# A Perceiver layer on one Trainium2 core: another place and another order for the first batch's context rows

**Trace summary.** The page is one execution under the profiler, slowest core; times in us unless marked ns, Lnnn a source line. Parts: engine busy times, 40 slices in busy tenths (PEclk is TensorE's granted clock), DMA queues, the critical chain, the costliest instruction groups (busy, mean ns, idle before and its releaser), DMA issues. The chain is left out here.

```text
span 3247.2 us, 61883 instructions
## 1 busy us (share of the span) xinstructions
PE 3067.8 (94%) x25870; PEld 2681.5 (83%) x25870; DVE 1685.5 (52%) x2791; ACT 1446.7 (45%) x2978; POOL 116.0 (4%) x88
## 2 busy tenths in 40 slices
PE   6899999999999999999999999999979889989997
PEld 5788888888888888888888888888846689979997
DVE  5355655655565556556555655655533665540001
ACT  3355555555555555555555555555532430012111
POOL 0000000000000000000000000000040220100001
PEclk9799999999999999999999999999989855589998
DMA  7311221121122112112211211211170000118661
GB/s 311 111 51 39 75 65 43 39 76 58 39 75 65 45 44 74 54 39 75 65 45 46 76 49 39 75 52 46 33 190 1 17 34 0 58 73 301 249 229 61
DMA packets 234635, 252.87 MB, mean 78 GB/s; under 512 B 22301, under 2 KB 169917, under 8 KB 233908
## 3 DMA queue, kind: packets, MB, share of 16 engines
q1 hardware_dynamic: 232852, 241.46, 23.3%
q0 software_dynamic: 1280, 4.20, 0.4%
q10 hardware_dynamic: 288, 4.19, 0.3%
HBM read 215.09 MB, written 34.70 MB: 77 GB/s over the span
## 5 line engine op out<-in xcount | busy, mean ns | idle before, releaser
L272 PE MATMUL fills<-wv_group,ctxT_hi 128*128 128x256 f32 x4096 | 777.5, 285 | 1.3 <-DVE ctxT_lo L477 0.6
L280 PE MATMUL fills<-ctxT_hi,wk_pairs 128*128 128x512 f32 x2048 | 702.6, 404 | 0.6 <-DVE keys L492 0.6
L272 PEld LDWEIGHTS fills<-wv_group,ctxT_hi 128*128 128x128 f32 x4096 | 644.7, 189 | 23.9 <-issue 20.6
L492 DVE SCALAR_TENSOR_TENSOR keys<-fills,bk,keys 64x512 fp32r<-64x512 f32 x512 | 383.9, 750 | 406.0 <-ACT keys L409 402.3
L272 PE MATMUL fills<-wv_group,ctxT_lo 128*128 128x256 f32 x2048 | 572.1, 279 | 0.0
L409 ACT ACTIVATE keys<-fills,bk 64x512 fp32r<-64x512 f32 x512 | 349.9, 683 | 402.2 <-PE fills L280 399.0
L280 PEld LDWEIGHTS fills<-ctxT_hi,wk_pairs 128*128 128x128 f32 x2048 | 384.8, 188 | 102.2 <-issue 23.8
L280 PE MATMUL fills<-ctxT_lo,wk_pairs 128*128 128x512 f32 x1024 | 400.6, 391 | 0.0
L485 DVE TENSOR_TENSOR values<-fills,values 128x512 fp32r<-128x512 f32 x256 | 176.7, 690 | 416.7 <-ACT values L404 416.7
L272 PEld LDWEIGHTS fills<-wv_group,ctxT_lo 128*128 128x128 f32 x2048 | 386.7, 189 | 0.0
L529 DVE TENSOR_TENSOR probsT<-probsT_ps,probsT 128x512 fp32r<-128x512 f32 x504 | 348.3, 691 | 68.1 <-ACT probsT L441 59.5
(11 more groups left out here) (215 smaller groups left out, 3019.0 us busy)
## 6 DMA issues: line engine op xcount, KB each, us to landing
e_w<-in_L_ffn_W SPq DMA_DIRECT2D x64, 1024.0 KB, 8.8
ctx_stage<-in_ctx SPq DMA_DIRECT2D x128, 256.0 KB, 3.0
wv_group<-wv_split SPq DMA_DIRECT2D x64, 512.0 KB, 4.8
wk_pairs<-wk_split SPq DMA_DIRECT2D x128, 256.0 KB, 3.3
q<-q_split SPq DMA_DIRECT2D x256, 64.0 KB, 2.7
q_split<-p_qb SPq DMA_DIRECT2D x16, 512.0 KB, 3.7
o_parts<-o_half SPq DMA_DIRECT2D x128, 64.0 KB, 1.8
a_ua<-o_parts SPq DMA_DIRECT2D x32, 256.0 KB, 5.2
```

The source lines that it names most:

```text
L272: last = nc.tensor.matmul(pJ[:, bank[0], 256 * k:256 * k + 256], c[:, t, s:s + P], wv[:, w, t, :], start=t + n == 0, stop=t == DT - 1 and ...
L280: last = nc.tensor.matmul(pJ[:, bank[0], :], wk[:, p, w, t, :], c[:, t, 512 * j:512 * j + 512], start=t + n == 0, stop=t == DT - 1 and n == 2)
L492: last = nc.vector.scalar_tensor_tensor(out=keys[lo_rows(j), x, 512 * j:512 * j + 512], in0=pJ[DK * a:DK * a + DK, bk_, :], scalar=bk_sb[h ...
```

**Starting point.**

| | us |
|---|---|
| median of 3 runs | 3251.17 (3250.95 to 3255.56) |
| profiled execution | 3249.1 |
| its span | 3247.2 |
| prepare, up to the last query projection | 0 to 76.17 |
| turns of the first batch's context | 85.63 to 108.94 |
| first group's fills, up to the first head's probabilities | 108.94 to 160 |

**Task.**

```python
q = jnp.einsum('btd,dhk->bthk', query, Wq) + bq      # query = layernorm(x)
k = jnp.einsum('bsd,dhk->bshk', key, Wk) + bk        # key = value = ctx_1024
v = jnp.einsum('bsd,dhk->bshk', value, Wv) + bv
q = q * (1.0 / np.sqrt(DK)).astype(np.float32)
scores = jnp.einsum('bshk,bthk->bhts', k, q)
probs = jax.nn.softmax(scores, axis=-1)
attn = jnp.einsum('bhts,bshk->bthk', probs, v)
out = jnp.einsum('bthk,hkd->btd', attn, Wo) + bo
```

**Modification.** The 16 context tiles of the first batch get a place of their own, `ctx_first`, 32 KB in each partition. It lies where the keys will be written later, and there, during prepare, x (`p_x`, first 16 KB) and the query buffers (`p_qb`, last 16 KB) lie; for this `keys` moves to the right end of SBUF, and so do x, `qb` and the split weights `w_p` (into the place of the turned context).

- SP loads tiles 0 to 7 within prepare, when x is normalised and behind the raw value weights, ahead of the query stores.
- prepare no longer ends with SP's wait for the stores. In the next block SP waits for the stored weights, loads the value weights, waits for the query stores, loads tiles 8 to 15 and then bias, key weights and queries. ACT waits for the stored weights before it writes the first turned rows over them.
- The 16 turns go through the four banks of `pS`. Turns and fills are mixed by two formulas: four turns, a value fill, and then two turns and a value fill in alternation, until the turns are used up.
- The key bias is waited for at the first key fill.

```diff
+    def first_turn(u):
+        return u if u < 4 else u + u // 2 - 1
+
+    def first_fill(m):
+        return min(4 + 3 * m, ST + m)
+
+    FIRST_ORDER = sorted([(first_turn(u), True, u) for u in range(ST)] + [(first_fill(m), False, m) for m in range(16)])
...
-        keys = sb("keys", [P, XG, S], F32R)
+        keys = nc.alloc_sbuf_tensor_at("keys", [P, XG, S], F32R, offset=key_space)
...
+            sp.wait_ge(first.w_out, 64)
+            wv_load(sp, 0)
+            for n in range(4):
+                sp.wait_ge(first.q_out[n], 16 * 4)
+            for u in range(ST // 2, ST):
+                ctx_load(sp, 0, u)
             with nc.allow_non_contiguous_dma(reason="the bias, once"):
...
-            for u in range(NS):
-                ctx_load(sp, 0, u)
-            for u in range(NS, ST):
-                sp.wait_ge(filled, u - NS + 1)
-                ctx_load(sp, 0, u)
-                if u == NS + 1:
-                    wv_load(sp, 0)
             wk_load(sp, 0, 0)
...
+            def first_ctx_fill(u):
+
+                first.wait(pe, u)
+                if u >= 4:
+                    pe.wait_ge(fill_lo, first_turn(u - 4) + 1)
+                for t in range(DT):
+                    last = nc.tensor.transpose(pS[:, 512 * (u % 4) + P * t:512 * (u % 4) + P * t + P],
+                                               first.rows[:, u, P * t:P * t + P], ident[:, :])
+                last.then_inc(filled, 1)
+
+            def first_vk_fill(m):
+
+                i, j = m // 4, m % 4
+                if m == 0:
+                    pe.wait_ge(wv_in, 32)
+                if j == 0 and i >= 2:
+                    pe.wait_ge(wk_in[i - 2], 32)
+                if i < 2:
+                    pe.wait_ge(fill_lo, max(first_turn(2 * m + 1), first_fill(m - 2) if m >= 2 else 0) + 1)
+                    v_fill(0, j, i)
+                else:
+                    pe.wait_ge(fill_lo, first_fill(m - 2) + 1)
+                    k_fill(i - 2, j)
...
+            for _, turn, n in FIRST_ORDER:
+                if turn:
+                    first_ctx_fill(n)
+                    continue
+                if n == 14:
                     score(0, 0)
...
-            act.wait_ge(bias_in, 32)
-            for u in range(ST):
-                fill_hi_ctx(u, u % 2, u)
-            for m in range(16):
-                fill_hi_vk(ST + m, m % 2, 0, m // 4, m % 4)
-                if m == 14:
+            act.wait_ge(first.w_out, 64)
+            for no, turn, n in FIRST_ORDER:
+                if turn:
+                    first_hi_ctx(n)
+                    continue
+                if n == 8:
+                    act.wait_ge(bias_in, 32)
+                fill_hi_vk(no, n % 2, 0, n // 4, n % 4)
+                if n == 14:
...
+class FirstContext:
+
+    def __init__(self, nc, key_space, sem):
+        self.rows = nc.alloc_sbuf_tensor_at("ctx_first", [P, ST, D], F32, offset=key_space)
+        self.landed = [sem("ctx_first0"), sem("ctx_first1"), sem("ctx_first2")]
...
+    def load(self, sp, ctx, u):
+        sp.dma_start(self.rows[:, u, :], ctx[0, P * u:P * u + P, :]).then_inc(self.landed[max(u // 4 - 1, 0)], 16)
+
+    def wait(self, pe, u):
+        pe.wait_ge(self.landed[max(u // 4 - 1, 0)], 64 if u >= ST // 2 else 128)
...
             sp.dma_start(raw[:, 0, :, :], wv.rearrange("(t p) h k -> p t (h k)", p=P)).then_inc(w_in[1], 16)
+            sp.wait_ge(normed, B)
+            for u in range(ST // 2):
+                first.load(sp, ctx, u)
             for n in range(16):
...
-            sp.wait_ge(w_out, 64)
-            for n in range(4):
-                sp.wait_ge(q_out[n], 16 * 4)
-
```

More of the change, by code:

```diff
@@ L56, in add, with cross_attention @@
                                 ALU.add).then_inc(self.added, 1)
-def cross_attention(nc, ctx, wk_split, wv_split, q_split, bk, ident, o_parts, row_scale, shared, early, xo, x_bv, aw, used,
+def cross_attention(nc, ctx, wk_split, wv_split, q_split, bk, ident, o_parts, row_scale, shared, key_space, first, early, xo, x_bv, aw, used,
                     batches=B):
@@ L158, in ctx_load @@
         def ctx_load(sp, b, u):
+            if b == 0:
+                first.load(sp, ctx, u)
+                return
             sp.dma_start(stage[:, u % NS, :], ctx[b, P * u:P * u + P, :]).then_inc(ctx_in[u % NS], 16)
@@ L303, in score @@
                                                PRO + fill_no(16 * g - 16 + 11 + 4 * (i // 2), last) + 1))
-                if h or not first[0]:
+                if h or not fresh[0]:
                     pe.wait_ge(exped, 64 * b + 4 * h)
@@ L338, in weigh @@
                 last.then_inc(weighed, 1)
-            first = [True]
+            fresh = [True]
             def batch(b, last):
@@ L372, in batch @@
                 weigh(b, XH - 1, 3)
-            for u in range(ST):
[L375 to L382, removed]
-            for m in range(16):
-                if m == 14:
+            for _, turn, n in FIRST_ORDER:
[3 more added lines that the diff above has]
+                if n == 14:
                     score(0, 0)
-                    first[0] = False
-                bank[0] = m % 2
-                fill(ST + m, 0, m // 4, m % 4)
+                    fresh[0] = False
+                bank[0] = n % 2
+                first_vk_fill(n)
             for b in range(batches - 1):
@@ L394, in _, with first_hi_ctx @@
         def _(act):
+            def first_hi_ctx(u):
+                act.wait_ge(filled, first_turn(u) + 1)
+                nc.scalar.copy(ctx_hi[:, :, P * u:P * u + P],
+                               pS[:, 512 * (u % 4):512 * (u % 4) + 512].rearrange("p (t s) -> p t s", t=DT)).then_inc(fill_hi, 1)
             def fill_hi_ctx(no, bk_, u):
@@ L548, in _ @@
             dve.sem_inc(scale_out, 16)
[L549 to L553, removed]
+            for no, turn, n in FIRST_ORDER:
+                if turn:
+                    first_lo_ctx(n)
+                    continue
+                if n == 8:
+                    dve.wait_ge(bias_in, 32)
+                if n == 14:
                     maxima(0, 0)
-                fill_lo_vk(ST + m, m % 2, 0, m // 4, m % 4)
+                fill_lo_vk(no, n % 2, 0, n // 4, n % 4)
             for b in range(batches - 1):
@@ L575, in norm_steps, with prepare @@
     step(nc.vector.bn_aggr(mv[:, t, :], stats[:, t, :]))
-def prepare(nc, x, wq, bq, wk, wv, ident, wk_split, wv_split, q_split, used):
+class FirstContext:
+    def __init__(self, nc, key_space, sem):
+        self.rows = nc.alloc_sbuf_tensor_at("ctx_first", [P, ST, D], F32, offset=key_space)
+        self.landed = [sem("ctx_first0"), sem("ctx_first1"), sem("ctx_first2")]
+        self.w_out = sem("p_w_out")
+        self.q_out = [sem(f"p_q_out{n}") for n in range(4)]
+    def load(self, sp, ctx, u):
+        sp.dma_start(self.rows[:, u, :], ctx[0, P * u:P * u + P, :]).then_inc(self.landed[max(u // 4 - 1, 0)], 16)
+    def wait(self, pe, u):
+        pe.wait_ge(self.landed[max(u // 4 - 1, 0)], 64 if u >= ST // 2 else 128)
+def prepare(nc, x, ctx, wq, bq, wk, wv, ident, wk_split, wv_split, q_split, shared, key_space, first, used):
     es = ExitStack()
@@ L590, in prepare @@
         wq_p = sb("p_wqp", [P, 2, DT, WX], F32R)
-        w_p = sb("p_wp", [P, 2, 2, DT, WX], F32R)
+        w_p = nc.alloc_sbuf_tensor_at("p_wp", [P, 2, 2, DT, WX], F32R, offset=shared)
         bq_sb = sb("p_bq", [P, XH // 2], F32)
@@ L606, in prepare @@
         w_in = [sem("p_w_in0"), sem("p_w_in1")]
-        w_out = sem("p_w_out")
-        q_out = [sem(f"p_q_out{n}") for n in range(4)]
+        w_out, q_out = first.w_out, first.q_out
         made = sem("p_made")
@@ L1846, in perceiver @@
     with nc.sbuf_tensor("ident", [P, P], F32) as ident:
-        prepare(nc, x, xWq, xbq, xWk, xWv, ident, wk_split, wv_split, q_split, used)
-        shared_space, small = ExitStack(), ExitStack()
+        shared_space, keys_space, small = ExitStack(), ExitStack(), ExitStack()
         shared_space.enter_context(nc.sbuf_tensor("shared", [P, 2 * DT * S], F32, side="right"))
+        keys_space.enter_context(nc.sbuf_tensor("key_space", [P, XG * S], F32, side="right"))
         shared = SBUF_END - 4 * 2 * DT * S
+        key_space = shared - 4 * XG * S
+        first = FirstContext(nc, key_space, lambda n: new_semaphore(nc, n, used))
+        prepare(nc, x, ctx_1024, xWq, xbq, xWk, xWv, ident, wk_split, wv_split, q_split, shared, key_space, first, used)
         early = Early(nc, shared, lambda n, shape: small.enter_context(nc.sbuf_tensor(n, shape, F32)),
                       lambda n: new_semaphore(nc, n, used))
-        cross_attention(nc, ctx_1024, wk_split, wv_split, q_split, xbk, ident, o_parts, row_scale, shared, early, xWo, xbv,
+        cross_attention(nc, ctx_1024, wk_split, wv_split, q_split, xbk, ident, o_parts, row_scale, shared, key_space, first, early, xWo, xbv,
                         (aWq, aWk, aWv), used)
+        keys_space.close()
         with ExitStack() as kept:
```

14 lines of the change are left out of this document (8 added, 6 removed).

**Forecast.** TensorE, busy 94% of the span, was taken as the bound, winnable only where idle or slow. First fill 24.0 us earlier, less 4.3 for turns, gives 19.7 us less: 3231.5 from 3251.17, range 3226.5 to 3238.

**Effect.** Change in run time: -0.59%.

The changed kernel takes 3232.71 us (median of four runs, 3232.17 to 3233.11) against 3252.57 for the kernel before in the same comparison (3250.95 to 3255.56): a ratio of 0.9941, 95% interval 0.9928 to 0.9953. The forecast was 3231.5. The profiled execution took 3232.99 us with a span of 3231.1.

A forecast was written before the change was run, and what follows sets the result against it.

The forecast's parts named there:

- The loads ahead cost nothing: Prepare: eight early context loads delay the first query store 0 to 1.1 us; PE feels none, cost taken as 0.
- The block opens without the stores: Start of second block: without the wait for query stores it opens at 78.9 instead of 81.20; PE's first turns start then.
- The value weights set the first fill: Second block: the value weights, issued first, land 5.4 us after 79.5, so the first fill starts at 84.9 (83.3 to 86.2).
- The 1.8 us more of the estimate by the Trainium skill's HBM latency at high load: Value weights' transfer: a store to HBM just ahead would add 1.8 us, making the sum 3233.3; not adopted.
- The clock falls before the first fill: First value fill: after PE's idle it runs at half clock, 5.49 us instead of 2.83, as before; counts 0.
- The rival of a clock that stays low through the mix: Turns and fills over six banks keep the clock low: 47.5 us lost against 19.7 won, 3279; chance 0.03.
- The oscillation that the Trainium skill tells of: Mixed turns and fills: small idles between groups in changing PSUM banks make the clock oscillate, partly supporting a low clock.
- A turn in the mix costs 0.36 us: Between value fills: twelve turns at 0.36 us of PE each take back 4.3 us, with 11.9 as the other end.
- the sum: First fill 24.0 us earlier, turns take 4.3 back: 19.7 us less, 3231.5 for the median.
- The lead carries through: Everything from the first score on comes about 19.7 us earlier; rival of gain lost further on: 3251, chance 0.03.

The follow-up runs named there:

- e7_wv_ahead_in_place: Changed kernel with the first group's value weights loaded in prepare behind the 13th query store, to their own unchanged address: 3226.86 us, 0.9928 of the kernel before.
- e6_busy_wait: Changed kernel with 36 extra transposes on PE behind the fourth turn, into a bank nobody reads, while the value weights travel: 3231.4 us.
- e8_wv_place: Changed kernel with the value weights moved right below the keys (byte 122848 instead of 33952), loaded at the changed kernel's time: 3261.43 us.
- e11_wv_place_less_64: e8_wv_place with the value weights 64 bytes lower (byte 122784 instead of 122848), nothing else moved: 3231.04 us.

**Why the prediction was right, point by point.**

*The loads ahead cost nothing.* Right. The projections run on unbroken, and everything in prepare is late by the 0.2 us by which x came later in this trace.

*The block opens without the stores.* Right: the value weights go out at 79.04 (78.9 forecast) and the first turn starts at 79.09.

*The value weights set the first fill.* Right: 85.18 against 84.9, of which 0.2 is prepare's. The pair landed within 5.4 us of the second issue, the value taken. In e7_wv_ahead_in_place, without this transfer, the wait is gone. The 1.8 us more of the estimate by the Trainium skill's HBM latency at high load (DMA: Bandwidth & Descriptors, Latency and other measured facts) are not in the trace.

*The clock falls before the first fill.* Right: 5.29 us at 0.50, and e6_busy_wait has the fill at 1.00 by removing the idle. How much of the fill it takes differs from trace to trace (4.17 to 5.29 us). The rival of a clock that stays low through the mix did not come: 0.99 from 90.47 on. The oscillation that the Trainium skill tells of (TensorE: Matmul & The Clock Gate, A second HAM failure mode: psum-queue depth-cycling) is not seen with six banks in turn; but no idle stands between the groups here (PE is busy for 24.87 of 24.87 us), so this run does not put it to the test.

*A turn in the mix costs 0.36 us.* Too small. From one pair of turns to the next it is 3.70, less 2.83 for the fill 0.87 a pair:

```profile
98.78 0.36 PE L306 MATMUL fills<-wv_group,ctxT_hi 128*128 128x256 f32 x1
98.98 0.28 PE L306 MATMUL fills<-wv_group,ctxT_lo 128*128 128x256 f32 x1
99.10 0.28 PE L306 MATMUL fills<-wv_group,ctxT_hi 128*128 128x256 f32 x1
```

The pair itself takes 98.78 - 97.99 = 0.79, and the first matmul behind it 0.20 where the next takes 0.12. The row measured a turn followed by other work but not this restart. From the first value fill to the first key fill the changed kernel takes 30.16 us, the kernel before 25.21 (108.94 to 134.15); 4.95 for the turns with a first fill 0.2 shorter, against 4.3 in the sum.

*The lead carries through.* In the main. It is 18.7 at the marker (140.10 less 121.41), where the sum had 19.7: 0.2 prepare, 0.7 the turns. The end has 16.1, and the difference lies in the clock. In the changed kernel's trace:

```profile
147.00:151.00 4.00, 3.90 (x26) 3.07 (x27) 2.63 (x6) 0.59 (x1) 0.00 (x0) 1.00 0.20 71
352.00:358.00 6.00, 5.91 (x37) 5.70 (x37) 2.27 (x7) 1.26 (x3) 0.00 (x0) 0.72 0.30 92
628.00:634.00 6.00, 4.54 (x14) 3.55 (x15) 3.27 (x5) 2.80 (x7) 0.00 (x0) 0.72 0.26 87
2046.00:2052.00 6.00, 6.00 (x25) 4.80 (x26) 1.85 (x3) 2.68 (x7) 0.00 (x0) 0.72 0.25 87
```

The idle of 2.3 us that cost the kernel before its clock in the earlier trace rows did not do so here, and the lead grew to 20.2 at the turns between the first two batches. There (PE idles 1.76 us twice), and between two other pairs of batches, the changed kernel's clock fell instead, and each took about 1.5 us. These idles are the same in both traces; which of them the clock falls behind differs from execution to execution. So the medians answer to the sum better than the two profiles do: they are 19.9 apart in this comparison, and 18.5 with the 3251.17 that the forecast started from. That the measured time lies 1.2 us from the forecast is in part luck: a single low stretch more or less moves an execution by 1.5. The new places of keys and values add nothing in the steady state: the lead is 16.8 at the turns behind the third batch (931.02 less 914.18) and 17.1 behind the seventh (2063.12 less 2045.98).

The experiments also put the gain into shares: the early loads some 7 to 8 us and the four banks 7.7 to 8.5; the wait moved behind the barrier 1.2 to 4; the mix of turns and fills about nothing by itself. They overlap and need not add up.

**What to carry to other kernels.**

Where a stage ends in a barrier and the next begins with a load, look for a stretch in the earlier stage in which the DMA engines are empty, and for dead SBUF to load into; then ask which transfer is the next to be waited for, as the value weights were here, and move it too. Ask what work a low clock falls under: it cost 2.5 us under the changed kernel's first fill, 1.4 under the four turns of e7_wv_ahead_in_place, and did not come where PE was kept busy (e6_busy_wait). And after any move of a matmul's operand in SBUF compare its steps in the steady state, since a placement can eat several times what the move won.

**What was not expected of the hardware.**

The pace of a stream of 128x256 fp32r matmuls with a weight load each depends on where the value weights, the operand of 256 columns, lie in SBUF: with them moved by 64 bytes and nothing else, it goes from 119.6 to 115.2 ns from start to start (e8_wv_place, e11_wv_place_less_64). In this kernel that is some 28 us. Seven kernels fit the distance to the turned context modulo 128 bytes: 115.2 to 115.7 ns with 64, 118.1 with 32, 119.5 to 119.6 with 0. That it is the distance, and not the address of the value weights by itself, is not shown, nor why it counts, nor whether it holds for other shapes.
